# Masked attention's pair bias on VectorE, routing among the last units, and tails behind each unit's scores

## The edit

The masked attention's bias for the exponential is no longer a matmul: VectorE adds it to the scores as it reads them from the bank, and ScalarE takes the exponential from there. The clamp of the row maxima goes; the bias for the maxima holds half of the large negative number in its place. In each unit the tail steps stand behind the scores, the first queries take two tiles and the next two come in unit 1, and gathers run three tiles ahead. The router's logits are computed in the units after the last scores, and in the second mixture the shared tiles start ahead of the ranks. There the carried projections of tiles 4 to 7 come before the last two blocks. ScalarE and GpSimd follow the same order. The core of the diff:

```diff
+    def query_part(self, x):
...
+        g, _, m = x
+        if g:
+            return m, g * self.group, (g + 1) * self.group - 1
+        return m % KD, m // KD * 2, m // KD * 2 + 1
...
         if self.layer == 0:
-            self.carried, self.first = [], self.projections(0)
+            self.carried, self.first = [], [x for x in self.projections(0) if x[1] != "q" or x[2] < KD]
         else:
-            self.carried = [x for x in self.projections(0) + self.projections(1) if x[1] != "q"]
-            self.first = [x for x in self.projections(0) if x[1] == "q"]
+            self.carried = [x for x in self.projections(1) + self.projections(0) if x[1] != "q"]
+            self.first = [x for x in self.projections(0) if x[1] == "q" and x[2] < KD]
         at_first = {"k": (0, 1), "v": (1, 2, 3, 3), "q": (4, 5)}
         later = {"q": (1, 3), "k": (2, 4), "v": (5, 5, 6, 6)}
         self.behind = {u: [] for u in range(units + 8)}
+        self.behind[1] += [x for x in self.projections(0) if x[1] == "q" and x[2] >= KD]
...
     def tail_steps(self, u):
-        steps = (2, 1, 2, 1) + (1,) * 8
-        k = self.group + sum(steps[:u])
+        steps = (2, 2, 2, 1, 1) + (1,) * 8
+        k = 2 + sum(steps[:u])
         return range(k, k + steps[u]) if u < len(steps) else ()
...
         if kind == "q":
-            t.wait_ge(*c.of_tile(c.xnT_ready, self.s, (g + 1) * self.group - 1))
+            src, w = c.xnT, self.wq
+            m, lo, hi = self.query_part(x)
+            t.wait_ge(*c.of_tile(c.xnT_ready, self.s, hi))
...
-            mm = t.matmul(bank, w[:, k, m * P:(m + 1) * P], src[:, k, g * self.tok:(g + 1) * self.tok],
+            mm = t.matmul(bank[:, 0:(hi + 1 - lo) * P], w[:, k, m * P:(m + 1) * P], src[:, k, lo * P:(hi + 1) * P],
                           start=k == 0, stop=k == KD - 1)
...
         c.take(2, 3)
-        if self.mask:
-            for j in range(2):
-                t.matmul(c.banks[2 + j].rearrange("p (h q) -> p h q", h=4), c.ident,
-                         self.r_k[b % 2][:, None, :].to_broadcast([P, 4, P]), start=True, stop=False, skip_group_check=True)
         t.wait_ge(*self.maxed.at(u + 1))
         for j in range(2):
             for i in range(4):
                 t.matmul(c.banks[2 + j][:, i * P:(i + 1) * P], self.maxes[u % 2][:, j, i:i + 1].to_broadcast([P, P]), c.neg_ident,
-                         start=not self.mask and i == 0, stop=False, skip_group_check=True)
+                         start=i == 0, stop=False, skip_group_check=True)
...
         mm.then_inc(*self.shifted.up())
-        c.freed[2] = c.freed[3] = self.exped.at(u + 1)
+        c.freed[2] = c.freed[3] = self.biased.at(2 * u + 2) if self.mask else self.exped.at(u + 1)
...
         for u in range(units + 8):
             if u >= 7 and u % 2 == 1 and u // 2 - 3 < B:
                 c.ln_turn(self.s + 1, u // 2 - 3)
-            for k in self.tail_steps(u):
-                self.tail.tail_pe(k, self.group, B)
             if u < units:
                 self.pe_scores_for_max(u)
+            if self.mask and 1 <= u <= units:
+                self.pe_scores_for_exp(u - 1)
             if 2 <= u <= units + 1:
                 self.pe_times_v(u - 2)
-            if 1 <= u <= units:
+            if not self.mask and 1 <= u <= units:
                 self.pe_scores_for_exp(u - 1)
+            for k in self.tail_steps(u):
+                self.tail.tail_pe(k, 2, B)
             for x in self.behind[u]:
                 self.pe_project(x)
             if u >= 4 and u % 2 == 0 and u // 2 - 2 < B:
                 self.pe_out_project(u // 2 - 2)
+            if u > units and u % 2 == 1:
+                self.ahead.pe_route(u // 2 - 4)
...
-            last = j == 1 and not self.mask
             v.tensor_reduce(self.maxes[u % 2][:, j, :], c.banks[j].rearrange("p (h k) -> p h k", h=4),
-                            AX.X, ALU.max).then_inc(*(self.maxed if last else c.vstep).up())
-        if self.mask:
-            v.wait_ge(*c.vstep.now())
-            v.tensor_scalar(self.maxes[u % 2], self.maxes[u % 2], -BIG / 2, None, ALU.max).then_inc(*self.maxed.up())
+                            AX.X, ALU.max).then_inc(*(self.maxed if j else c.vstep).up())
+    def dve_bias(self, u):
+        c, v, b = self.c, self.c.nc.vector, u // 2
+        v.wait_ge(*self.shifted.at(u + 1))
+        if u >= 2:
+            v.wait_ge(*self.weighed.at(u - 1))
+        for j in range(2):
+            v.tensor_tensor(self.probs[u % 2][:, j], c.banks[2 + j].rearrange("p (h q) -> p h q", h=4),
+                            self.r_k[b % 2][:, None, :].to_broadcast([P, 4, P]), ALU.add).then_inc(*self.biased.up())
...
         for u in range(units + 8):
+            if u < units:
+                self.dve_max(u)
             if u >= 6 and u % 2 == 0 and u // 2 - 3 < B:
                 c.ln_apply(self.s + 1, u // 2 - 3)
+            if self.mask and 1 <= u <= units:
+                self.dve_bias(u - 1)
+            if 2 <= u <= units + 1 and u % 2 == 1:
+                self.dve_normalize(u // 2 - 1)
             for k in self.tail_steps(u):
-                self.tail.tail_dve(k, self.group, B)
+                self.tail.tail_dve(k, 2, B)
             if u == 12:
                 self.ahead.ahead_dve()
-            if u < units:
-                self.dve_max(u)
-            if 2 <= u <= units + 1 and u % 2 == 1:
-                self.dve_normalize(u // 2 - 1)
             for x in self.behind[u]:
                 self.dve_project(x)
             if u >= 4 and u % 2 == 0 and u // 2 - 2 < B:
...
         if b >= 2:
-            g.wait_ge(*self.shifted.at(2 * (b - 2) + 2))
-        for n, dst in enumerate((self.r_q[i], self.r_k[i])):
-            g.tensor_scalar(self.neg, self.keep[i][n], BIG, -BIG, ALU.mult, ALU.add).then_inc(*c.gstep.up())
+            g.wait_ge(*self.biased.at(4 * (b - 2) + 4))
+        for n, (dst, big) in enumerate(((self.r_q[i], BIG / 2), (self.r_k[i], BIG))):
+            g.tensor_scalar(self.neg, self.keep[i][n], big, -big, ALU.mult, ALU.add).then_inc(*c.gstep.up())
...
         for u in range(units + 8):
             if self.mask and u < units and u % 2 == 1 and u // 2 + 1 < B:
                 self.pool_pair(u // 2 + 1)
             for k in self.tail_steps(u):
-                self.tail.tail_pool(k, self.group, B)
+                self.tail.tail_pool(k, 2, B)
...
     def pe(self):
         c, t = self.c, self.c.nc.tensor
-        BE = B * 8
-        t.wait_ge(*self.router_loaded.at(2 if self.shared else 1))
-        t.wait_ge(*c.of_tile(c.xnT_ready, self.s, B - 1))
-        c.take(0, 1, 2, 3, 4, 5)
-        for b in range(B):
-            for k in range(KD):
-                mm = t.matmul(c.banks[0][:, b * 8:(b + 1) * 8], c.xnT[:, k, b * P:(b + 1) * P], self.router[:, k, :],
-                              start=k == 0, stop=k == KD - 1)
-        mm.then_inc(*self.routed.up())
-        picks = self.both.rearrange("p b e -> p (b e)")
-        t.wait_ge(*self.picked.at(1))
-        t.matmul(c.banks[1][:, 0:BE], c.before, picks, start=True, stop=True)
-        t.matmul(c.banks[1][:, BE:2 * BE], c.ones, picks, start=True, stop=True).then_inc(*self.ranked.up())
-        c.freed[0] = c.freed[1] = self.pos_set.at(self.topk)
+        for b in range(self.routed_tiles, B):
+            self.pe_route(b)
+        c.take(1, 2, 3, 4, 5)
         if not self.shared:
-            self.behind.carry_pe()
+            self.pe_rank()
+            for g in (1, 0):
+                self.behind.carry_pe(g)
         for s in range(len(self.steps) + 1):
             if s < len(self.steps):
                 kind, i = self.steps[s]
@@ -1260,8 +1284,38 @@
                     self.pe_turn_block(i + 1)
             if s >= 1:
                 self.pe_down(s - 1)
+            if self.shared and s == 2:
+                self.pe_rank()
+            if self.shared and s == len(self.steps) - 3:
+                self.behind.carry_pe(1)
         if self.shared:
-            self.behind.carry_pe()
+            self.behind.carry_pe(0)
+    def pe_route(self, last):
+        c, t = self.c, self.c.nc.tensor
+        if self.routed_tiles == 0:
+            c.take(0)
+            t.wait_ge(*self.router_loaded.at(2 if self.shared else 1))
+        t.wait_ge(*c.of_tile(c.xnT_ready, self.s, last))
+        for b in range(self.routed_tiles, last + 1):
+            for k in range(KD):
+                mm = t.matmul(c.banks[0][:, b * 8:(b + 1) * 8], c.xnT[:, k, b * P:(b + 1) * P], self.router[:, k, :],
+                              start=b == 0 and k == 0, stop=k == KD - 1, skip_group_check=True)
+        self.routed_tiles = last + 1
+        if self.routed_tiles == B:
+            mm.then_inc(*self.routed.up())
+            c.freed[0] = self.logits_kept.at(1)
+    def pe_rank(self):
+        c, t, BE = self.c, self.c.nc.tensor, B * 8
+        rank = c.turn((self.layer, "rank"))
+        picks = self.both.rearrange("p b e -> p (b e)")
+        t.wait_ge(*self.picked.at(1))
```

(106 more changed lines are left out.)

22 lines of the change are left out of this document (10 added, 12 removed).

## The computation

```python
x = x + tanh(g_xattn[i]) * xattn_i(layernorm(x), ctx, ...)
x = x + tanh(g_ffn[i]) * ffn_i(layernorm(x), ...)
# xattn 0 to 2: 16 heads of 16; attention 1 has a pair bias and a mask:
scores = (scores + relative_time) * scale
scores = where(attn_mask, scores, -inf); attn = nan_to_num(softmax(scores))
# ffn 0: 8 experts, the best one of each token
# ffn 1: 8 experts, the two best by softmax + bias, weighted, and a shared expert for all tokens
# ffn 2: slots of 64 experts; ffn 3: 1024 small experts looked up by product keys
```

## Where the time went without the edit

| what | value |
|---|---|
| median of 3 runs | 2406.59 us (2405.22 to 2407.0) |
| the profiled execution's own time | 2405.36 us |
| its span | 2404.1 us |
| TensorE matmul busy | 2151.6 us (89%) |
| VectorE busy | 1211.3 us (50%) |
| ScalarE busy | 732.3 us (30%) |
| GpSimd busy | 510.1 us (21%) |
| mean granted TensorE clock | 0.941 |

### Its profile

How to read it: one execution, slowest core, us unless ns; L and a number is a source line. 1 busy time by engine, 2 the same in 40 slices (tenths; PEclk the granted TensorE clock), 3 DMA queues, 4 the chain that set the end, 5 groups by cost and what they waited for, 6 DMA issues and landing times.

```text
span 2404.1 us, 39357 instructions
## 1 busy us (share of the span) xinstructions
PE 2151.6 (89%) x15753; PEld 1559.8 (65%) x15753; DVE 1211.3 (50%) x2673; ACT 732.3 (30%) x1465; POOL 510.1 (21%) x737
## 2 busy tenths in 40 slices
PE   6898799878996999996798799998999999998887
PEld 3455688634555999993355255576876777775587
DVE  3564122244453222225466977767752554555487
ACT  3432111133311111112342333322224344332553
POOL 2321200164331400006321322320000000000265
PEclk9997899989996999997799999998999999998889
DMA  2002777411003449972100111186300000000000
GB/s 93 2 1 79 276 286 286 152 36 38 12 10 143 148 149 332 336 266 59 48 1 19 52 71 53 71 299 244 105 36 1 1 1 1 1 19 1 1 17 21
DMA packets 63996, 226.36 MB, mean 94 GB/s; under 512 B 13876, under 2 KB 38980, under 8 KB 48840
## 3 DMA queue, kind: packets, MB, share of 16 engines
q1 hardware_dynamic: 59208, 211.27, 24.6%
q0 software_dynamic: 4608, 12.59, 1.6%
HBM read 182.40 MB, written 41.43 MB: 93 GB/s over the span
## 4 chain that ended last, share of the span: by engine, by line
PE 80%; DVE 9%; POOL 4%; issue 4%; ACT 3%; DMA 1%; SPq 0%; DVEq 0%; POOLq 0%; ACTq 0%
PE bank L1217 14%; PE bank L1231 7%; PE bank L848 5%; PE bank L1786 5%; PE bank L1728 5%; PE bank L1675 4%; PE bank L472 4%; PE bank L449 4%; PE bank L405 3%; PE bank L137 3%; PE bank L906 3%; PE bank L916 3%; PE bank L841 2%; PE bank L440 2%; PE bank L445 2%
## 5 line engine op out<-in xcount | busy, mean ns | idle before, releaser
L1217 PE MATMUL bank<-block_T,expert_w 128*128 128x128 f32 (+1 forms) x2352 | 280.1, 278 | 1.6 <-issue 1.6
L1217 PEld LDWEIGHTS bank<-block_T,expert_w 128*128 128x128 f32 (+1 forms) x2352 | 271.5, 189 | 14.1 <-issue 9.3
L1395 DVE TENSOR_TENSOR hidden<-silu,bank 128x256 f32<-128x256 f32 x202 | 78.8, 390 | 292.9 <-ACT silu L1285 292.9
L154 POOL TENSOR_SCALAR ln_var_eps<-ln_mean_var 128x1 f32<-128x1 f32 x128 | 31.6, 247 | 873.2 <-DVE ln_mean_var L149 872.8
L1285 ACT ACTIVATE silu<-bank 128x256 f32<-128x256 f32 x202 | 72.5, 359 | 416.8 <-PE bank L1217 416.8
L540 ACT ACTIVATE probsT<-bank 128x512 f32<-128x512 f32 x192 | 104.2, 594 | 311.0 <-PE bank L449 310.7
L182 DVE SCALAR_TENSOR_TENSOR x_residual<-bank,gates,x_residual 128x256 f32<-128x256 f32 x80 | 38.7, 484 | 266.3 <-PE bank L483 144.2
L588 DVE TENSOR_REDUCE row_max<-bank 128x4 bf16<-128x512 f32 x192 | 123.1, 683 | 73.4 <-PE bank L427 72.8
L1468 POOL DMA_INDIRECT gathered<-sorted_y,pos_int x48 | 48.8, 1017 | 491.1 <-DMA sorted_y<-block_out 479.5
L137 PE MATMUL bank<-identity,x_normed 128*128 128x128 f32 x256 | 57.1, 311 | 100.8 <-DVE x_normed L162 91.0
L1231 PE MATMUL bank<-expert_w,hidden 128*128 128x256 f32 (+1 forms) x588 | 141.6, 383 | 0.0
(11 more groups left out here) (281 smaller groups left out, 4150.2 us busy)
## 6 DMA issues: line engine op xcount, KB each, us to landing
expert_w<-in_L_experts SPq DMA_DIRECT2D x39, 1536.0 KB, 8.9
expert_w<-in_L_experts SPq DMA_DIRECT2D x23, 2176.0 KB, 8.7
combine_exp_rows<-slot_logits SPq DMA_DIRECT2D x16, 1024.0 KB, 3.8
expert_w<-in_expert_w SPq DMA_DIRECT2D x11, 1024.0 KB, 7.7
dispatch<-combine_exp_rows SPq DMA_DIRECT2D x10, 1024.0 KB, 4.8
block_rows<-sorted_x SPq DMA_DIRECT2D x62, 128.0 KB, 8.6
sorted_y<-block_out SPq DMA_DIRECT2D x62, 128.0 KB, 8.8
slot_logits<-combine_exp_rows SPq DMA_DIRECT2D x6, 1024.0 KB, 4.8
```

Source lines behind the costliest of these rows:

```text
L1217: mm = t.matmul(c.banks[o][0:m, at:at + P], w[:, col:col + m], x_in[:, k, :], start=k == 0, stop=k == KD - 1)
```

## On the chip

Change in run time: -1.8%.

The changed kernel takes 2362.49 us (median of 4 runs, 2361.47 to 2364.52), the kernel before 2406.32 us (median of 4 runs, 2405.22 to 2407.0): ratio 0.982, 95% interval 0.9806 to 0.9835. That is 43.8 us faster, where 84 us were forecast; the time lies 4.5 us above the forecast range.

A forecast was written before the change was run, and what follows sets the result against it. TensorE was taken to bound the kernel nearly everywhere, with VectorE becoming slightly busier in the masked attention. Masked attention 49, third attention 15, routing 8 and shared tiles 12 summed to 84 us: 2322 us, between 2296 and 2358 us.

The forecast's parts named there:

- 49 were forecast: Masked attention, 505 to 737 us: bias moved from TensorE to VectorE, about 183 us where 232 stood, early units included.
- 15 forecast: Third attention's first units: two-tile queries, fewer gathers ahead, tails behind scores give back about half of TensorE's 32.5 us idle.
- its 20: Routing: 4 us in each of two layers from logits among the last units, plus 12 us from earlier shared tiles.
- tails behind the scores, which were expected to help: Part of the third attention's 15 us; in the masked attention, early units with tails at their end counted within 49 us.
- its way to the other side: Masked attention: VectorE's 44 us lengthens each unit's waits, tails last starve first units; about 2412 us; chance of slower 0.02.
- 12 forecast: Second mixture: shared tiles no longer wait for the places, gaining 12 of the 15.5 us after routing.
- 4 forecast: Routing put among the last units fills the wait for the last tile's norm: 4 us in each of two layers.
- The feared hold-up of the shared tiles by VectorE's routing chain: Second mixture: VectorE's routing chain still holds up the shared tiles' hidden products, so 12 of the 15.5 us.
- The price of the bias: Masked attention: 64 VectorE additions over 512 columns read from a bank, 691 ns each, 44 us in all.

## Looking back

### Why the prediction was right in its direction and wrong in its size

**Outcome and main cause.** The change gains 43.8 us where 84 were forecast. Of the 40 us between them 36 lie in the masked attention, which became 13.1 us shorter (267.8 to 254.7) where 49 were forecast, and 11 in the third attention (3.9, 15 forecast); the routing gave 8 more than its 20. The main cause of the loss against the forecast lies in the masked attention: in its first units matmul time taken off TensorE turned into waits for the tail tiles (13.3 us less busy, 13.7 us more waiting), and the tails' new place cost more (with the tails alone put back these units took 7.6 us less); its later units ran into GpSimd (with the pair bias alone made earlier there they took 11.2 us less). Two parts of the change carry the gain: with the routing alone put back the kernel lost 26.8 us of it, with the pair bias alone put back on TensorE 28.2 us. If the two add up, the rest of the change costs some 11 us on balance (26.8 + 28.2 less 43.8); a loss of 12.0 us is measured in the first twelve of the masked attention's 32 units (the stretch from the end of the first mixture to the start of unit 12 took 121.5 us before and 133.5 us after).

**The step that failed** is the 49 us for the masked attention: the step from two engines' busy times to the length of the stretch. The prediction took the 232 us from the first product with the values to the last, subtracted the removed matmuls from TensorE's work and added the additions to VectorE's (149 and 160 us after the change), and put the stretch at 183 us, as neither engine would be busy over nine tenths. It came out at 218 us (stretch, length, busy us of PE, PEld, DVE, ACT, POOL; clock; DMA):

```profile
500.00:718.00 218.00, 168.51 (x1860) 95.48 (x1858) 151.88 (x274) 69.69 (x120) 92.39 (x191) 0.91 0.08 22
```

VectorE's sum is about right (151.9 us). TensorE's isn't: it is busy for 168.5 us, in part because the matmuls that stayed took longer, at a mean granted clock of 0.91 (0.98 before); the same query projections took 840 ns a matmul in place of 618. And with TensorE busy for 77% and VectorE for 70%, neither engine's work set the length. From the end of the first mixture on, 12.0 us were lost up to unit 12 and 25.1 gained behind it. There were two reasons.

First, up to unit 12 (two units make a tile, and the gathered tail tiles come in during these units) the time isn't bound by either engine's work but by the two taking turns around the tail tiles: TensorE waits for rows of tail tiles for 47.3 of 133 us. In one unit of the changed kernel TensorE finished a unit's products, and then the transpose of a tail tile stood next in its order. VectorE's timeline over that wait:

```profile
549.90 1.27 DVE L607 TENSOR_REDUCE row_max<-bank 128x4 bf16<-128x512 f32 x2
551.08 1.28 DVE L617 TENSOR_TENSOR probsT<-bank,bias_kq 128x512 f32<-128x512 f32 x2
552.28 0.41 DVE L628 TENSOR_SCALAR recips<-bank 128x256 f32<-128x256 f32 x1
552.73 1.75 DVE L631 RECIPROCAL recips<-recips 128x256 f32<-128x256 f32 x1
554.51 0.42 DVE L633 TENSOR_TENSOR attn_outT<-bank,recips 128x256 f32<-128x256 f32 x1
554.86 0.47 DVE L1603 SCALAR_TENSOR_TENSOR x_residual<-gathered,gates,x_residual 128x256 f32<-128x256 f32 x1
555.36 0.43 DVE L147 BATCH_NORM_STATS2 ln_stats<-x_residual 128x6 f32<-128x256 f32 x1
555.83 0.18 DVE L149 BATCH_NORM_AGGREGATE ln_mean_var<-ln_stats 128x2 f32<-128x6 f32 x1
555.92 0.38 DVE L162 TENSOR_SCALAR x_normed<-x_residual,ln_mean_var,ln_rstd 128x256 f32<-128x256 f32 x1
```

and TensorE's:

```profile
550.35 0.62 PE L480 MATMUL bank<-probsT,ones_of_two_heads 128*32 128x128 f32 x16
556.45 0.66 PE L137 MATMUL bank<-identity,x_normed 128*128 128x128 f32 x2 [5.49 <-DVE x_normed L162]
556.90 1.06 PE L434 MATMUL bank<-bias_qk,identity_bf 128*128 128x512 bf16 x2
```

VectorE is without a gap from 549.9 to 556.3 us: maxima, bias, normalisation, tail. TensorE waits 5.49 us for the normed tile, and the next scores stand behind that wait (in other units a projection or an output projection too), though the last thing they needed, the pair bias, was ready at 554.6 us, 2.3 us before they began. The Trainium skill, page "PSUM — Partial Sum Buffer", section "Engine vs sequencer instructions", says that the queues of ScalarE, VectorE and GpSimd are strict FIFO and that matmuls start and end in program order; the trace agrees, with score matmuls held until 556.9 us behind a transpose from which they needed nothing. So matmul time taken away here bought nothing: with the bias back on TensorE the stretch up to unit 12 took 132.4 us, without it 133.5 us; TensorE was busy for 13.3 us less and waited 13.7 us longer.

The waits cost a second time, by TensorE's clock. Windows over the scores ahead of the wait shown and over those behind it (columns as above):

```profile
547.40:550.00 2.60, 2.60 (x28) 1.20 (x30) 1.11 (x4) 0.38 (x1) 1.29 (x2) 1.00 0.19 57
556.40:561.50 5.10, 5.05 (x28) 2.28 (x32) 1.61 (x3) 0.38 (x1) 1.63 (x2) 0.50 0.16 42
```

The same four groups of score matmuls took 2.5 us ahead of the wait, at a granted clock of 1.00, and 4.6 us behind it, at 0.50, the lower level of 1.2 GHz. Up to unit 12 the clock averages 0.78, where it was 0.87 before the change: the matmuls removed there had taken 24.2 us, and TensorE's busy time fell by 10.2 us only. How much of the 12.0 us is due to the clock wasn't taken apart.

And tails behind the scores, which were expected to help, cost: with the tails alone back at the start of the unit the stretch took 125.9 us, and with the first queries on four tiles again as well 124.2, against 121.5 before the change and 133.5 with it (with four tiles first and the tails left behind the scores 133.1). By the order of the code the tail step then stood behind the scores but ahead of the projections and the output projection, which had come ahead of the next unit's tail step before; that this is what costs was not tried by itself. Of the 2.7 us that stay over 121.5 it isn't known whether the additions on VectorE, the new order of the two products or the lower clock takes them. The prediction had named this danger as its way to the other side: that VectorE's additions would eat the gain and tails put last would starve the first units. The second half came true; the first did not, as the move of the bias cost 1.1 us up to unit 12 and gained 24.4 us behind it.

Second, behind unit 12 the shorter units ran into GpSimd, which the sum had left out; it is busy for less than half of the time (46.64 of 112 us). The next tile's pair bias stood there behind the layer norm's power of an earlier tile, so the last units couldn't take less than output projection, statistics, power, pair bias and scores one after another, 10.46 us for two. With only the pair bias moved ahead of the power they took 8.73 us, TensorE's wait for the pair bias fell from 11.9 to 2.2 us behind unit 12, and the kernel took 2353.15 us, 7.7 us less than the change (each against the kernel before on its own chip).

**Routing: right, and undersized.** 20 us were forecast (4 in each layer, and 12 of the wait ahead of the shared tiles); the stretches from an attention's last product with the values to the mixture's first expert matmul shrank by 4.5 and 23.8 us. Of the 23.8 the wait ahead of the shared tiles gives 15.0 (15.5 us became 0.5; 12 forecast), and the router's matmuls with the last tile's norm 8.8 (4 forecast), 4.2 of these by the clock, as the last section shows. The feared hold-up of the shared tiles by VectorE's routing chain didn't come: the first shared tile starts 0.5 us after the last router matmul, and mixture 1 takes as long as before plus the 7.6 us of carried projections that moved into it. In mixture 0 the gain of the early logits was cut short: the places (the rows to which the scatter writes the tokens) were ready at 229 us, 7.9 us sooner after the attention's end than before, but the scatter began only about 4.4 us sooner, as it waited for the zeroing of its target:

```profile
220.31 11.67 DMA sorted_x<-block_rows
232.01 0.82 issue
232.84 1.25 POOL sorted_x L1524
```

**Third attention: oversized.** 15 us were forecast. It ends 11.5 us sooner after mixture 1 (219.6 us, 231.1 before), but 7.6 us of that are carried projections now done in the mixture: net 3.9 us. With the first queries on four tiles again, and all else as changed, it took 214.2 us, where the kernels that start on two tiles with the tails behind the scores took 219.6 to 223.1: the early start on two tiles, which brings two more tiles and a second set of projections into the units, costs more here than it gives. With four tiles first and the tails at the start of a unit it took 225.7 us, so in this attention the tails' place behind the scores helps when four tiles come first; with two tiles first no such gain shows (223.1 us with the tails at the start of a unit).

**The price of the bias was right:** 686 ns an addition, and from unit 12 on the move alone gains 24.4 us (145.6 less 121.2).

**Not settled:** the 2.9 us more in the stages behind the third attention, whose code didn't change; the six kernels of the experiments, with the same code there, took 1094.3 to 1097.1 us, so it is within what that stretch varies.

### What to carry to other kernels

Before an engine's work is taken as time won, look at what ends its waits in that stage: where two engines took turns within a unit, work removed from the one that waits turned into wait (13.3 us of it into 13.7), and the waits lowered the clock for the work that stayed. A step moved behind the scores should also stand behind whatever else could run during its wait; this follows from the order of the code and was not tried. After each such gain, follow the ring that closes a unit through every engine, also those busy less than half of the time: here GpSimd's place in the order, not its load, set the next limit. Work that only fills a wait at a stage's end (the routing here) was a gain that nothing behind it took back, and it was worth more because it ran at a higher clock.

### What was not expected of the hardware

The router's 64 small matmuls took 13.81 us before, 216 ns each; after the change 52 of them took 7.06 us, 136 ns each. The difference goes with the clock: 216 ns at 0.50 would be 132 ns at 0.82. Windows before, both routings and the 8 us ahead of the second (stretch, length, busy, clock, DMA):

```profile
216.20:230.00 13.80, 13.78 (x64) 13.72 (x64) 0.00 (x0) 0.00 (x0) 0.07 (x1) 0.50 0.78 271
738.00:746.00 8.00, 3.13 (x8) 1.92 (x8) 3.83 (x7) 0.70 (x2) 3.33 (x8) 0.58 0.31 78
746.20:760.00 13.80, 13.76 (x64) 13.66 (x64) 0.00 (x0) 0.00 (x0) 0.18 (x2) 0.50 0.99 377
```

and after:

```profile
718.30:725.20 6.90, 6.90 (x53) 6.90 (x53) 2.92 (x4) 0.00 (x0) 0.85 (x2) 0.82 0.01 2
725.20:732.60 7.40, 5.24 (x21) 4.61 (x20) 1.85 (x6) 0.77 (x2) 2.80 (x9) 0.50 0.41 126
```

Before, TensorE had been busy for 3.1 of the 8 us ahead of the routing, in which the granted clock averages 0.58, and then ran all of it at 0.50, the lower level of 1.2 GHz, though it was busy throughout. After, the 52 matmuls follow the full units, and the mean is 0.82 in their stretch. With the routing alone put back behind the last unit, the 64 took 13.79 us again, at 0.50. So moving such work right behind busy stretches made it cheaper by 80 ns a matmul (4.2 us over the 52), which no sum of its earlier duration shows.
